# Embedding rows fetched one by one by SyncE from ids in its registers, in place of GpSimd's indirect gathers

**Trace summary.** The page is one execution under the profiler, slowest core; times in us unless marked ns, Lnnn a source line. Parts: engine busy times, 40 slices in busy tenths (PEclk is TensorE's granted clock), DMA queues, the critical chain, the costliest instruction groups (busy, mean ns, idle before and its releaser), DMA issues.

```text
span 10942.2 us, 119040 instructions
## 1 busy us (share of the span) xinstructions
PE 6671.8 (61%) x20046; PEld 3859.1 (35%) x20046; DVE 8329.3 (76%) x41188; ACT 3855.3 (35%) x10954; POOL 8067.1 (74%) x8329
## 2 busy tenths in 40 slices
PE   4566666665666666666666666666666666666663
PEld 3333333333333333333333333333333333333331
DVE  6777787787777777877877778778777777787784
ACT  1333333333333333333333333333333333333332
POOL 2777777777777777777777777777777777777777
PEclk7777777777777777777777777777777777777776
DMA  1333333333333333333333333333333333333333
GB/s 39 102 103 102 103 101 102 103 101 102 102 102 102 102 102 103 101 102 103 102 102 103 102 103 101 102 103 101 102 102 102 102 102 102 103 102 102 102 102 98
DMA packets 419437, 1098.56 MB, mean 100 GB/s; under 512 B 136161, under 2 KB 154210, under 8 KB 418914
## 3 DMA queue, kind: packets, MB, share of 16 engines
q0 software_dynamic: 397888, 1084.76, 34.7%
q1 hardware_dynamic: 21026, 9.45, 0.3%
HBM read 1085.28 MB, written 8.39 MB: 100 GB/s over the span
## 4 chain that ended last, share of the span: by engine, by line
POOL 46%; DVE 22%; issue 18%; PE 9%; DMA 2%; DVEq 2%; ACT 1%; POOLq 0%; SPq 0%; ACTq 0%; PEldq 0%
POOL ring L383 45%; DVE half_i L1069 5%; DVE half_s L1064 3%; PE ps_mix L596 3%; DVE ring L1140 2%; DMA ring<-table,x_index 2%; DVE best_p L1095 1%; DVE expert L1108 1%; POOL emb_rows L370 1%; PE ps_wide L477 1%; DVE masked_v L1104 1%; DVEq L833 1%; PE ps_wide L444 1%; DVE best_s L1089 1%; PE ps_pair L571 1%
## 5 line engine op out<-in xcount | busy, mean ns | idle before, releaser
L383 POOL DMA_INDIRECT ring<-table,x_index x8192 | 7939.0, 969 | 2722.0 <-issue 2462.5
L596 PE MATMUL ps_mix<-ring,cst 128*128 128x512 f32 x4096 | 2425.4, 751 | 801.4 <-ACT ring L751 801.4
L1140 DVE SCALAR_TENSOR_TENSOR ring<-ring,x_expert 128x128 f32<-128x128 f32 x8192 | 1838.2, 287 | 1149.0 <-DMA ring<-table,x_index 1144.3
L751 ACT ACTIVATE ring<-ring,value 128x128 f32<-128x128 f32 x8192 | 2452.7, 388 | 559.2 <-DVE value L1147 559.2
L596 PEld LDWEIGHTS ps_mix<-ring,cst 128*128 128x128 f32 x4096 | 983.9, 249 | 2039.2 <-issue 1151.6
L438 PE MATMUL ps_tr<-cst,xhat 128*128 128x128 f32 x512 | 155.3, 400 | 1430.8 <-DVE xhat L905 1430.8
L518 PE MATMUL ps_wide<-masked_v,weights 128*128 128x272 f32 x4096 | 1006.3, 400 | 27.6 <-DVE picked L1012 23.6
L518 PEld LDWEIGHTS ps_wide<-masked_v,weights 128*128 128x128 f32 x4096 | 760.8, 191 | 288.3 <-DVE picked L1012 117.9
L1140 DVE DVE_READ_ACCUMULATOR ring<-ring,x_expert 128x1 f32 x8192 | 668.2, 82 | 0.0
L438 PEld LDWEIGHTS ps_tr<-cst,xhat 128*128 128x128 f32 x512 | 70.7, 186 | 1560.8 <-DVE xhat L905 1537.2
L1016 DVE TENSOR_REDUCE hashed<-picked 128x136 f32<-128x544 f32 x512 | 548.1, 1071 | 46.7
(11 more groups left out here) (208 smaller groups left out, 10719.8 us busy)
## 6 DMA issues: line engine op xcount, KB each, us to landing
ring<-table,x_index POOLq DMA_INDIRECT x8192, 2.9
out<-out_rows SPq DMA_DIRECT2D x128, 64.0 KB
emb_rows<-emb,ids_now POOLq DMA_INDIRECT x128, 3.4
w_sb<-w POOLq DMA_DIRECT2D x2, 512.0 KB, 6.2
ring<-wq POOLq DMA_DIRECT2D x1, 512.0 KB, 8.3
ring<-keysT POOLq DMA_DIRECT2D x1, 512.0 KB, 9.0
ring<-wblk SPq DMA_DIRECT2D x1, 256.0 KB
cst<-consts SPq DMA_DIRECT2D x1, 174.5 KB
```

The lines of the kernel that those rows point to most:

```text
L383: pool.indirect_dma_start(out=ring[:, g % RING, s, :, :].rearrange("p a d -> p (a d)"), out_offset=None, in_=table, in_offset=bass.Indirec ...
L596: mm = pe.matmul(ps_mix[:, :, :], ident, ring[:, g % RING, 4 * n:4 * n + 4, 1, :], start=(first and n == 0), stop=(g % (GROUPS // TILES) = ...
L751: ins = act.activation(ring[:, g % RING, s, 1, :], ring[:, g % RING, s, 1, :], ACT.Copy, scale=value[:, g % RING, s:s + 1])
L1140: ins = dve.scalar_tensor_tensor(row, row, 1.0, x_expert[:, t, :], ALU.mult, ALU.mult, accum_out=dot[:, g % 2, s:s + 1])
```

**Starting point.**

- median of 3 runs: 10,930.07 us (10,919.92 to 10,944.01)
- profiled execution, span: 10,942.2 us
- busy: POOL (GpSimd), DVE (VectorE), PE, ACT: 74%, 76%, 61%, 35%
- chain that ended last, share by engine: POOL 46%, DVE 22%, issue 18%, PE 9%, DMA 2%
- expert gathers, L383: 8,192, mean 969 ns, 7,939.0 us in all; idle before them 2,722.0 us, of it 2,462.5 us "issue"
- embedding gathers, L370: 128, 3.4 us from issue to landing
- expert gathers, from issue to landing: 2.9 us (median)
- DMA queues: software 34.7% of 16 engines' span, hardware 0.3%

**Task.**

```python
h = emb[x] + pos[:, :x.shape[1], :]
x1, x2 = (h, jnp.zeros_like(h))
for l in range(NL):
    y1 = x1 + lsh_attention(layer_norm(x2, ...), Wqk[l], Wv[l], Wo[l], rots[l])
    y2 = x2 + ffn(layer_norm(y1, ...), W1[l], b1[l], W2[l], b2[l])
    x1, x2 = (y1, y2)
h = (x1 + x2) / 2
h = h + linear_attention(layernorm(h))
# experts, on layernorm(h):
s, idx = jax.lax.top_k(sub_scores, K)
best_s, best_pos = jax.lax.top_k(all_scores, K)
indices = jnp.take_along_axis(all_idx, best_pos, axis=-1)
x = gelu(jnp.einsum('nd,nhkd->nhk', q_tok, w_down_embed[indices]))
out = jnp.einsum('nhk,nhkd->nd', x * softmax(best_s), w_up_embed[indices])
```

**Change tried.** SyncE fetches the embedding rows of every batch but the first two. At the start VectorE also writes the wrapped and clamped ids back into ids_rows, and SyncE stores them to a DRAM tensor, ids_safe. For each batch SyncE waits until the earlier embedding rows have been added (y1_made), brings the batch's 256 ids into one row of SBUF, loads 16 of them at a time into registers, and issues one DMA of one row (512 bytes) for each. One output store of the batch before stands between the two tiles' rows, the other behind all rows. VectorE waits for emb_here, which SyncE counts up once when all 16 groups of rows have landed. GpSimd's loop holds only the expert gathers; the copy into ids_now is left for the first two batches alone. The diff, cut to its core:

```diff
+IDS_AT_ONCE = 16
+GATHERED_FIRST = 2
...
+    ids_safe = nc.dram_tensor("ids_safe", (batches, SEQ), I32, kind="Internal").ap()
...
+        ids_line = b2_row[:, :].bitcast(I32)
...
-        emb_here = sig("emb_here", 16 * TILES)
+        emb_gathered = sig("emb_gathered", 16 * TILES)
+        emb_part = [sig(f"emb_part{n}", 16 * IDS_AT_ONCE) for n in range(SEQ // IDS_AT_ONCE)]
+        emb_here = sig("emb_here", 1)
+        ids_fetched = sig("ids_fetched", 16)
...
-            def store(it):
-                for t in range(TILES):
-                    sp.wait_ge(out_ready.sem, out_ready.at(it, t + 1))
-                    sp.dma_start(out[bass.ds(it * SEQ + t * P, P), :], out_rows[:, t, :]).then_inc(stored[t].sem, 16)
-
-            with sp.Fori(0, batches - 1) as i:
-                store(i)
-            store(batches - 1)
+            def store(it, t):
+                sp.wait_ge(out_ready.sem, out_ready.at(it, t + 1))
+                sp.dma_start(out[bass.ds(it * SEQ + t * P, P), :], out_rows[:, t, :]).then_inc(stored[t].sem, 16)
+
+            def fetch_ids(it):
+                sp.dma_start(ids_line[:, :], ids_safe[bass.ds(it, 1), :]).then_inc(ids_fetched.sem, 16)
+                sp.wait_ge(ids_fetched.sem, ids_fetched.at(it - GATHERED_FIRST, 16))
+                sp.sem_inc(sync_passed, 1)
+
+            def embed_rows(it, t):
+
+                for part in range(P // IDS_AT_ONCE):
+                    first = part * IDS_AT_ONCE
+                    _, numbers = nc.values_load_multi_w_load_instructions(
+                        ids_line[:, t * P + first:t * P + first + IDS_AT_ONCE], engines=(mybir.EngineType.SP,),
+                        min_val=0, max_val=vocabulary - 1, skip_runtime_bounds_check_because="the vector engine clamped them")
+                    here = emb_part[t * (P // IDS_AT_ONCE) + part]
+                    for n, number in enumerate(numbers):
+                        sp.dma_start(emb_rows[first + n:first + n + 1, t, :], emb[bass.ds(number, 1), :]).then_inc(here.sem, 16)
+
+            def embeddings_here(it):
+                for here in emb_part:
+                    sp.wait_ge(here.sem, here.at(it - GATHERED_FIRST, 16 * IDS_AT_ONCE))
+                sp.sem_inc(emb_here.sem, 1)
+
+            sp.wait_ge(ids_clamped, 1)
+            sp.dma_start(ids_safe.rearrange("b (t p) -> (b t) p", p=P), ids_rows[0:ids.shape[0], :]).then_inc(ids_saved, 16)
+            sp.wait_ge(ids_saved, 16)
+            sp.wait_ge(y1_made.sem, y1_made.at(1, 1))
+            fetch_ids(2)
+            for t in range(TILES):
+                embed_rows(2, t)
+            embeddings_here(2)
+            store(0, 0)
+            with sp.Fori(1, batches - 2) as i:
+                sp.wait_ge(y1_made.sem, y1_made.at(i + 1, 1))
+                sp.sem_inc(sync_passed, 1)
+                fetch_ids(i + 2)
+                embed_rows(i + 2, 0)
+                store(i - 1, 1)
+                embed_rows(i + 2, 1)
+                embeddings_here(i + 2)
+                store(i, 0)
+            store(batches - 3, 1)
+            for it in (batches - 2, batches - 1):
+                for t in range(TILES):
+                    store(it, t)
...
-                        in_offset=bass.IndirectOffsetOnAxis(ap=ids_now[:, t:t + 1], axis=0)).then_inc(emb_here.sem, 16)
+                        in_offset=bass.IndirectOffsetOnAxis(ap=ids_now[:, t:t + 1], axis=0)).then_inc(emb_gathered.sem, 16)
...
-                gather_experts(i, range(0, 3))
-                gather_embeddings(i + 2)
-                gather_experts(i, range(3, GROUPS))
+                gather_experts(i, range(GROUPS))
...
+            step(dve.tensor_scalar(ids_f[0:n_ids, :], ids_f[0:n_ids, :], 0.0, float(vocabulary - 1), ALU.max, ALU.min).then_inc(ids_wrapped, 1))
+            dve.tensor_copy(ids_rows[0:n_ids, :], ids_f[0:n_ids, :]).then_inc(ids_clamped, 1)
...
-                dve.tensor_copy(ids_now[:, :], ids_col[:, bass.ds(it * TILES, TILES)]).then_inc(ids_ready.sem, 1)
-
-            def embed(it):
-                dve.wait_ge(emb_here.sem, emb_here.at(it, 16 * TILES))
+                dve.tensor_copy(ids_now[:, :], ids_col[:, it * TILES:(it + 1) * TILES]).then_inc(ids_ready.sem, 1)
+
+            def embed(it, gathered_first=False):
+                if gathered_first:
+                    dve.wait_ge(emb_gathered.sem, emb_gathered.at(it, 16 * TILES))
+                else:
+                    dve.wait_ge(emb_here.sem, emb_here.at(it - GATHERED_FIRST, 1))
                 dve.tensor_tensor(y1[:, :, :], emb_rows[:, :, :], pos_sb[:, :, :], ALU.add).then_inc(y1_made.sem, 1)
...
-            def head(it, tower=True, ids_left=True):
-
-
-                if ids_left:
-                    ids_ahead(it + 2)
+            def head(it, tower=True):
...
-                    embed(it + 2)
+                    embed(it + 2, gathered_first)
```

More of the change, by code:

```diff
@@ L244, in build @@
         ids_wrapped = sem("ids_wrapped")
+        ids_clamped = sem("ids_clamped")
+        ids_saved = sem("ids_saved")
+        sync_passed = sem("sync_passed")
         setup_scaled = sem("setup_scaled")
@@ L854, in _ @@
             step(dve.tensor_tensor(ids_f[0:n_ids, :], ids_f[0:n_ids, :], ids_wrap[0:n_ids, :], ALU.add))
-            dve.tensor_scalar(ids_f[0:n_ids, :], ids_f[0:n_ids, :], 0.0, float(vocabulary - 1), ALU.max, ALU.min).then_inc(ids_wrapped, 1)
+            step(dve.tensor_scalar(ids_f[0:n_ids, :], ids_f[0:n_ids, :], 0.0, float(vocabulary - 1), ALU.max, ALU.min).then_inc(ids_wrapped, 1))
+            dve.tensor_copy(ids_rows[0:n_ids, :], ids_f[0:n_ids, :]).then_inc(ids_clamped, 1)
             dve.memset(ones_row[:, :], 1.0)
@@ L1215, in head, with tail @@
                     hand_over_numbers(0)
-            def tail(it, tower=True, groups=True, next_one=True):
+            def tail(it, tower=True, groups=True, next_one=True, gathered_first=False):
                 if tower:
-                    embed(it + 2)
+                    embed(it + 2, gathered_first)
                 if groups:
@@ L1266, in _ @@
             ids_ahead(0)
-            tail(-2, groups=False, next_one=False)
+            tail(-2, groups=False, next_one=False, gathered_first=True)
             ids_ahead(1)
@@ L1288, in _ @@
             hand_over_numbers(0)
-            tail(-1, groups=False)
+            tail(-1, groups=False, gathered_first=True)
             with dve.Fori(0, batches - 2) as i:
@@ L1292, in _ @@
                 tail(i)
-            head(batches - 2, ids_left=False)
+            head(batches - 2)
             tail(batches - 2, tower=False)
-            head(batches - 1, tower=False, ids_left=False)
+            head(batches - 1, tower=False)
             tail(batches - 1, tower=False, next_one=False)
```

**After the run.** Change in run time: -1.2%.

The changed kernel took 10,799.76 us (median of 4 runs, 10,792.52 to 10,806.24), the kernel before 10,934.07 us on the same chip: a ratio of 0.9878 with a 95% interval of 0.9864 to 0.9892, some 133 us less. The profiled execution spans 10,792.9 us, 149.3 us less than the one before.

The account below looks back on a forecast made before the run. GpSimd's loop was taken as the bound: about 98 gathers, one landing, 39 us of VectorE. Saving 155 us gave 10,775 us; some 20 us given back made 10,795 us, range 10,750 to 11,200.

Parts of the forecast that it names:

- The gain of 155 us: GpSimd's loop: two gathers fewer before group 5's landing save 2.5 us a batch over 62 batches; VectorE, waiting 8.2 us, can follow.
- 20 us given back: Gather landings: 256 more small transfers a batch on the DMA engines make gathers land later, costing some 20 us.
- A row at 0.5 us: SyncE's row fetching: each of 256 rows a batch takes 0.5 us, so SyncE ends in time and GpSimd's gain stays.
- the 0.332 us of a store: SyncE's issue of one row transfer, taken to cost as much as issuing a store, 0.332 us.
- the 0.05 us that was taken for the gap: SyncE's row fetching: a small gap in each row, assumed to be 0.05 us.
- the two bounds of a move (0.029) and an issue (0.332): SyncE's register load per row: costing about a move makes a row 0.44 us, costing an issue makes it 0.74 us.
- The way to the other side: SyncE's loop: at 0.70 us a row it takes 185 us, ending near 12,100 us; chance of slower 0.28.
- The loop before the change, put at 166.5 us: The batch loop of the kernel before, taken as 166.5 us; SyncE's loop at 185 us would be some 19 us above.

**Why the prediction was right, and where a term was off.**

**The main cause.** The kernel got faster because two gathers left the stretch of GpSimd's loop that sets the length of a batch: the gathers up to the end of group 5 (the sixth of a batch's eight groups of 16), their landing, and VectorE's 39 us from there to the expert numbers (x_index) that let GpSimd go on. With the two gathers taken out and nothing put in their place, the kernel took 10,763.32 us against 10,928.56 us, 165 us less (ratio 0.9851, 0.9836 to 0.9866). With the two gathers merely moved behind group 5, where GpSimd had 1.55 or 2.81 us a batch to wait anyway, it took 10,811.63 us (ratio 0.9891): nearly as much as the whole change gained, with as many gathers as before. So it was the place of the gathers, more than their number, that cost the time.

**The gain of 155 us (2 gathers of 1.25 us in 62 batches), with VectorE able to follow:** it holds. With the two gathers taken out alone 165 us were measured, with an interval about 16 us wide to each side.

**20 us given back, because the transfers would make gathers land later:** the size was near by luck, the reason was wrong. SyncE's fetching costs some 30 us (the changed kernel at 0.9878, the one without any fetching at 0.9851), but the median landing only went from 2.9 to 3.0 us, which is 6 us at one landing in each of 62 batches. The 30 us are expert gathers that take longer on GpSimd: 7,969.4 us with the fetching, 7,939.6 us without. A gather takes 0.95 us, and up to 2.13 us in the changed kernel when it starts just after a long VectorE instruction on two SBUF operands: it ends 0.82 us after that instruction's end. The gathers under one such instruction, the product that makes the masked values (masked_v<-v_one,seen), make up 27.6 of the 30 us. At equal offsets such a gather loses the same with and without SyncE's work; with it, bad offsets are more frequent. With SyncE fetching beside GpSimd's own embedding gathers the kernel took 10,981.2 us, 53 us more than before; the landing stayed at 2.9 us and the expert gathers grew (8,001.1 us against 7,939.0). Why SyncE's work changes the offsets is open. On the long gathers the Trainium skill, SBUF — State Buffer, section "SBUF: two separate sides", says that VectorE and GpSimd share a pair of SBUF ports as an exclusive lock, held for a whole instruction by whichever starts first; it counts VectorE instructions with two SBUF inputs among those that take it, against GpSimd instructions that read SBUF. The trace agrees in the order and in the length: the gather that started 0.09 us after VectorE took 2.03 us, until 0.82 us after the end of that instruction, and the one that started 0.12 us before it 0.95 us. What in the gather is held up, no run here shows.

**A row at 0.5 us, so that SyncE ends in time:** measured 0.488 us, and VectorE never waited for the rows; SyncE waited 27.4 us a batch for the buffer to come free. That the sum came out was in part luck, as two terms behind the 0.5 were off and made up for each other: the issue of a row took 0.225 us, not the 0.332 us of a store, and the rest of a row (0.488 - 0.225 - 0.029 - 0.077 = 0.157 us, of it 0.037 us of a second register instruction and 0.120 us that show no instruction) was three times the 0.05 us that was taken for the gap. The register loads took 1.231 us for 16 ids, 0.077 us each, between the two bounds of a move (0.029) and an issue (0.332). For such a load the Trainium skill, DMA: Bandwidth & Descriptors, section "Latency and other measured facts", gives a floor of about 600 ns for `tensor_load`; the trace's shortest is 1,146 ns for 16 values, above it.

**The way to the other side, a SyncE loop longer than GpSimd's above about 0.62 us a row:** it is real, and was not reached. SyncE's waits in each batch, 27.4 us for the buffer and 2.8 us for VectorE's output at the store before, put the limit at 0.488 + 30.2 / 256 = 0.61 us a row, an estimate. (The loop before the change, put at 166.5 us, measures 167.6 us.) With 384 rows a batch in place of 256 the kernel took 12,853.95 us, with 41.8 us of wait for the rows in every batch.

**What to carry to other kernels.**

When an engine issues without a pause, look for the one wait that it still has in each turn, and follow the loop back through what releases it: work that the engine does while that release is on its way costs nothing until the wait is used up, and work ahead of that costs its whole length. Moving work there may gain nearly as much as taking it away: here 117 us for one moved call, 133 us for moving the work to another engine.
Before giving an idle engine many small jobs, add up its own loop (issue, register loads, gaps, fetch and landing), since a second loop that closes on the same buffer takes over as soon as it is the longer one.

**What the runs showed of the hardware.**

- SyncE needs 0.488 us for a DMA of one 512-byte row whose address comes from a register loaded from SBUF: issue 0.225 us, two register instructions 0.029 and 0.037 us, a sixteenth of a load of 16 values 0.077 us, and 0.120 us in which nothing is shown.
- GpSimd's waits for x_index are 1.55 or 2.81 us long in the kernel before (22 and 41 of them, besides the first), with hardly a value between: the two lengths differ by 1.25 us, the step from one gather to the next. VectorE's stretch from the landing to the end of x_index is 39.6 us in the batches with the short wait and 40.6 us in the others; why it takes these two lengths is open.
- A gather on GpSimd that starts 0.05 us or more after the start of a long VectorE instruction on two SBUF operands ends 0.82 us after that instruction's end: up to 2.13 us in the changed kernel, and 2.21 us where both engines fetched, in place of 0.95 us. One that starts up to 0.3 us ahead of it loses 0.01 us in the mean. The 328 gathers that started under a reduction with one operand, up to 1.1 us long, took at most 0.949 us. With a step of 1.25 us between gathers, a shift of some 0.2 us between the engines was worth 27 us here.
